# Loading each adjacency chunk with two DMAs of 512 KB in place of one of 1 MB

## The chip, the core and the metric

The kernel runs on one core of a Trainium2 chip. The metric is the device time of one execution in microseconds (us). Before the change it is 1039.83 us, the median of three runs (1037.52 to 1042.48).

## What is computed

One graph layer over N = 8192 nodes with F = 128 features, all in float32. `adj` is an 8192 x 8192 matrix (256 MB) that is read from memory.

```
degree = sum(adj, axis=1)                       # row sums
d_is   = degree ** -0.5
out    = (d_is[:, None] * adj * d_is[None, :]) @ (x @ weight)
result = layernorm(x + out, axis=-1)            # no scale, no bias, eps 1e-5
```

A row of `out` needs all of `x @ weight`, each of its rows scaled by its own `d_is`. So a column block of `adj` can be multiplied only when the row sums of the row block with the same number are complete.

## The kernel before

The matrix is cut into 16 x 16 blocks of 512 x 512 (`S` = 16, `C` = 512, 1 MB each). The kernel goes through 16 columns k = 0..15. In column k, TensorE multiplies the 16 blocks of that column, one after the other, with the scaled support of row block k (`scaled`). A block that is loaded for this is called a chunk: [128 partitions, B = 4, 512], 8 KB in each partition, laid out so that TensorE contracts over the column index. Each product of a chunk is folded by VectorE (DVE) into an accumulator in SBUF (`fold`, L780), or stays in PSUM for four row blocks ("resident"). From column 7 on some chunks are split by ScalarE (ACT) and DVE into a high and a low part, half a chunk at a time, and multiplied in a cheaper form (`hi`, `lo`).

Before column k can start, the degree of row block k must be known. It comes from two sources:

- Chunks near the diagonal. Row block r has its first three or four blocks, from the diagonal on, loaded ahead into the `cache` (8 slots, "kept"), and DVE adds them up (L751, L759, L731); the chunks of earlier columns that lie in row r are added as they come by in the stream.
- The far blocks of row r, right of those, are read a second time in the natural layout, in pieces of 512 KB (4 KB in each partition) or, for the first block where it is alone, 256 KB (2 KB in each partition). ACT sums a piece in one instruction (L569). Four buffers (`natural`) hold these pieces. The first piece of row r + 1 waits on ACT until DVE has reduced the sums of row r (`far_reduced`, L803).

Then TensorE sums over the partitions (L650), DVE forms the degree (L810), GpSimd (POOL) the power -0.5 (L538), and ACT the scaled support (L581). For column k + 1 this stands in TensorE's order after the chunk at position 13 of column k (`prepare`).

Two DMA queues feed this. SP's queue (q1 in the profile) carries the chunks: a ring of 6 slots (`stream`, L488) for those used once, and the cache (L495). Their order is the list `LOADS`, built in code; a load waits on SP until its slot is free (TensorE has multiplied the chunk there, and DVE has summed it, where it is summed). ACT's queue (q10) carries the natural pieces (L558); a new piece is issued when ACT begins to sum an earlier one. Both queues run on the same 16 DMA engines.

The order of the work on DVE and ACT is made ahead of the run by a planner (`plan`). It goes through all tasks with an assumed time for each, and lets the two queues take turns on the DMA in packets of a fixed size. Only the order that it returns is used.

Of the kernel before, what the change touches and what calls it, by code (L numbers as in the profile page):

```python
# [18 lines left out]
H = 2  # L19
EPS = 1e-5  # L20

RING = 6
KEPT_SLOTS = 8
NATURAL = 4
FAR_W = 2
# [128 lines left out]
def plan():  # L154
# [55 lines left out]
    for k in range(S):  # L210
        for pos in range(S):
# [3 lines left out]
            at = 16.0 * k + pos  # L215
# [46 lines left out]
    busy, events, now, turn_of = set(), [], 0.0, 0  # L262
    sent = {"SP": deque(), "FAR": deque()}
    next_in = {engine: 0 for engine in queues}
    while True:
        for engine in ready:
            while ready[engine] and engine not in busy:
                if engine in queues:
                    at = next_in[engine]
                    name = queues[engine][at] if at < len(queues[engine]) else None  # L270
                    if name not in ready[engine]:
                        break
                    next_in[engine] += 1
                else:
                    name = min(ready[engine], key=lambda name: tasks[name][3])
                ready[engine].remove(name)
                order[engine].append(name)
                if engine in sent:
                    sent[engine].append([name, tasks[name][1]])
                elif engine == "none":  # L280
                    events.append((now, name, "seen"))
                else:
                    busy.add(engine)
                    events.append((now + tasks[name][1], name, "end"))
        if "DMA" not in busy and (sent["SP"] or sent["FAR"]):
            turn_of += 1
            queue = sent["SP"] if (turn_of % 2 or not sent["FAR"]) and sent["SP"] else sent["FAR"]
            queue[0][1] -= 0.0625
            busy.add("DMA")
            events.append((now + 0.0625 * 2.47, queue.popleft()[0] if queue[0][1] < 1e-6 else None, "moved"))  # L290
        if not events:
            break
        event = min(events, key=lambda event: event[0])
        events.remove(event)
        now, name, what = event
        if what == "moved":
            busy.remove("DMA")
            if name:
                events.append((now + 2.0, name, "seen"))
        elif what == "end":  # L300
            busy.remove(tasks[name][0])
            events.append((now + tasks[name][4], name, "seen"))
        else:
            for other in after[name]:
                waits[other] -= 1
                if not waits[other]:
                    ready[tasks[other][0]].append(other)
    assert not any(waits.values())
    return order["DVE"], order["ACT"], now


VECTOR, SCALAR, _ = plan()
SUMS = [work[1:] for work in VECTOR if work[0] == "sum"]
SUM_AT = {load: n for n, load in enumerate(SUMS)}


def row_of(load):
    kind, a, b = load
    return ROWS[a][b] if kind == "stream" else a
# [9 lines left out]
def gnn_layernorm(nc, adj_t, adj_n, x_t, x_n, weight, out):  # L329
    with ExitStack() as ctx:  # L330
        def sb(name, shape, kind=F32):
            return ctx.enter_context(nc.sbuf_tensor(name, shape, kind))
# [4 lines left out]
        def sem(name):  # L337
            return ctx.enter_context(nc.semaphore(name))


        stream = sb("stream", [P, RING, B, C])
        cache = sb("cache", [P, KEPT_SLOTS, B, C])
# [33 lines left out]
        def row_acc(r):  # L376
            if r < 8:
                return row_acc_old[:, r, :]
            return row_acc_mid[:, r - 8, :] if r < 12 else row_acc_new[:, r - 12, :]
# [24 lines left out]
        stream_loaded = [sem(f"stream_loaded{i}") for i in range(RING)]  # L404
        kept_loaded = [sem(f"kept_loaded{i}") for i in range(KEPT_SLOTS)]
# [35 lines left out]
        def multiplied(k, pos):  # L441
            return S * k + pos + 1

        def chunk_in(k, pos):

            if pos < CACHED[k]:
                at, turn_there, _ = KEPT_AT[ROWS[k][pos], k]
                return cache[:, at, :, :], kept_loaded[at], 16 * (turn_there + 1)
            q = RING_AT["stream", k, pos]
            return stream[:, q % RING, :, :], stream_loaded[q % RING], 16 * (q // RING + 1)  # L450

        def wait_half_used(engine, k, pos, h):

# [16 lines left out]
        @block.sync  # L470
        def _(sp):
            sp.dma_start(w_sb[:, :], weight).then_inc(weight_loaded, 16)

            def load_xt(r):
                if r > 0:
                    sp.wait_ge(support_ready, r)
                sp.dma_start(xt[:, :], x_t[r]).then_inc(xt_loaded, 16)

            def load_ringed(q):
                if q >= RING:  # L480
                    before = RINGED[q - RING]
                    if before in SUM_AT:
                        sp.wait_ge(pair_done, SUM_AT[before] + 1)
                    if before[0] == "stream":
                        sp.wait_ge(chunk_multiplied, multiplied(before[1], before[2]))
                kind, a, b = RINGED[q]
                block_t = adj_t[a, ROWS[a][b]] if kind == "stream" else adj_t[b, a]
                sp.dma_start(stream[:, q % RING, :, :], block_t).then_inc(stream_loaded[q % RING], 16)  # L488

            def load_kept(r, j):  # L490
                at, _, before = KEPT_AT[r, j]
                if before is not None:
                    row, k = before
                    sp.wait_ge(chunk_multiplied, multiplied(k, ROWS[k].index(row)))
                sp.dma_start(cache[:, at, :, :], adj_t[j, r]).then_inc(kept_loaded[at], 16)  # L495

            def load_x_res(g):
                sp.wait_ge(chunk_multiplied, idle_after)
                sp.dma_start(cache[:, idle[g], :, :], x_n[g]).then_inc(xres_loaded[g], 16)

            def store(p):
                sp.wait_ge(result_ready, B * (p + 1))
                sp.dma_start(out[ROWS[LAST][p]], result[:, p % RESULTS, :, :])\
                    .then_inc(stored[p % RESULTS], 16)

            load_xt(0)
            for load in LOADS:
                kind, a, b = load
                if kind == "stream" and b == S // 2 and a < LAST:
                    load_xt(a + 1)  # L510
                if kind == "stream" and a == S - 2 and b >= S - XG:
                    load_x_res(b - (S - XG))
                if kind == "kept":
                    load_kept(a, b)
                else:
                    load_ringed(RING_AT[load])
                if kind == "stream" and a == LAST and b - RING - 4 >= 0:
                    store(b - RING - 4)
            for p in range(S - RING - 4, S):
                store(p)  # L520
            for i in range(RESULTS):
                sp.wait_ge(stored[i], 16 * (S // RESULTS))
# [194 lines left out]
        def _(dve):  # L717
# [19 lines left out]
            def sum_chunk(load):  # L737
                n, r = SUM_AT[load], row_of(load)
                first, last = FIRST_SUM[r] == load, LAST_SUM[r] == load
                kind, a, b = load  # L740
                if kind == "kept":
                    at, turn_there, _ = KEPT_AT[a, b]
                    chunk = cache[:, at, :, :]
                    dve.wait_ge(kept_loaded[at], 16 * (turn_there + 1))
                else:
                    q = RING_AT[load]
                    chunk = stream[:, q % RING, :, :]
                    dve.wait_ge(stream_loaded[q % RING], 16 * (q // RING + 1))
                if n:
                    dve.wait_ge(quad_done, n)  # L750
                nc.vector.tensor_tensor(pair_sum[:, :, :], chunk[:, 0:2, :], chunk[:, 2:4, :],  # L751
                                        ALU.add).then_inc(pair_done, 1)
                if added[0]:
                    dve.wait_ge(row_added, added[0])
                add_row()
                dve.wait_ge(pair_done, n + 1)
                if added[0]:
                    dve.wait_ge(row_added, added[0])
                nc.vector.tensor_tensor(row_acc(r) if first else quad_sum[:, :],  # L759
                                        pair_sum[:, 0, :], pair_sum[:, 1, :],  # L760
                                        ALU.add).then_inc(quad_done, 1)
                if not first:
                    waiting.append((n, r, last))
                if last:
                    add_row()
# [122 lines left out]
```

## Time and profile before

| | |
|---|---|
| median of three runs | 1039.83 us |
| the profiled execution | 1037.25 us, its span 1035.2 us |
| TensorE (PE) busy | 899.4 us, 87% of the span |
| DVE, ACT busy | 732.1 us (71%), 357.8 us (35%) |
| moved by DMA | 370.79 MB, mean 358 GB/s |
| SP's queue q1, ACT's queue q10 | 287.39 MB, 82.85 MB |
| chunks: ring, cache | 211 and 51 DMAs of 1 MB, median 9.0 and 9.5 us to landing |
| natural pieces | 132 of 512 KB, 52 of 256 KB, median 11.1 and 8.4 us to landing |

The page cuts the span into 40 slices of 25.9 us. In the slices of the first half nearly every DMA digit is a 9; TensorE has low digits in the first three slices and some others among the first fourteen, and is at 9 nearly throughout after that. The mean rate of the DMA falls in the second half.

### The profile page before, as it was taken

What the parts mean: (1) busy time and instruction counts of PE and PEld (TensorE: products, weight loads), DVE (VectorE), ACT (ScalarE), POOL (GpSimd) and SP (SyncE); (2) the same over time, 40 slices, a digit from 0 to 9 for tenths busy, and PEclk for the clock granted to TensorE, in tenths of its full rate; (3) what the DMA queues carried; (4) which work ended last, traced back from release to release, by engine and by line L of the source; (5) the groups of instructions that cost most, each with busy time, mean ns of one, the idle gap of its engine ahead of it and who ended that gap; (6) DMA issues with size and microseconds to landing.
All of it is one profiled execution on the core that took longest, in us unless ns stands there. A gap on an engine that the chain in (4) does not pass through costs nothing.

```text
span 1035.2 us, 8728 instructions
## 1 busy us (share of the span) xinstructions
PE 899.4 (87%) x2596; PEld 469.9 (45%) x2596; DVE 732.1 (71%) x1083; ACT 357.8 (35%) x624; POOL 44.2 (4%) x40
## 2 busy tenths in 40 slices
PE   0059779579998699999999999899999999999995
PEld 0024334234444244443445455455556665666452
DVE  4447578368975588757696877787868876867575
ACT  2343333343232432323052423323322443444243
POOL 0000000000000000000000000000000000000122
PEclk9999989879999799999999999999999999999998
DMA  9999999989999999999999989997969797859581
GB/s 371 418 382 414 417 414 417 414 315 401 414 416 417 393 383 414 418 414 416 401 371 414 378 354 352 348 341 307 356 235 368 255 352 294 334 212 423 194 319 73
DMA packets 69598, 370.79 MB, mean 358 GB/s; under 512 B 7728, under 2 KB 7856, under 8 KB 35504
## 3 DMA queue, kind: packets, MB, share of 16 engines
q1 hardware_dynamic: 43056, 287.39, 69.9%
q10 hardware_dynamic: 26496, 82.85, 20.7%
q8 instruction: 21, 0.34, 0.1%
q14 instruction: 25, 0.20, 0.1%
HBM read 366.02 MB, written 4.19 MB: 358 GB/s over the span
## 4 chain that ended last, share of the span: by engine, by line
PE 52%; DMA 39%; DVE 4%; issue 2%; ACT 1%; POOL 0%; ACTq 0%; DVEq 0%; SPq 0%
DMA natural<-adj_n 32%; PE prod L672 29%; PE resident L672 8%; DMA stream<-adj_t 6%; PE prod L686 4%; PE prod L690 3%; PE prod L688 3%; DVE lo L796 1%; PE resident L686 1%; PE resident L690 1%; PE resident L688 1%; PE support L643 1%; DMA cache<-adj_t 1%; PE deg_ps L650 1%; DVE pair_sum L751 1%
## 5 line engine op out<-in xcount | busy, mean ns | idle before, releaser
L672 PE MATMUL prod<-stream,scaled 128*128 128x512 f32 x928 | 408.2, 593 | 2.5 <-DVE out_acc L780 2.0
L569 ACT ACTIVATE natural<-natural 128x1024 f32<-128x1024 f32 (+1 forms) x184 | 172.0, 935 | 399.9 <-DMA natural<-adj_n 333.3
L672 PEld LDWEIGHTS prod<-stream,scaled 128*128 128x128 f32 x928 | 174.4, 190 | 207.6 <-issue 201.9
L672 PE MATMUL prod<-cache,scaled 128*128 128x512 f32 x264 | 126.9, 635 | 63.5 <-ACT scaled L581 60.3
L751 DVE TENSOR_TENSOR pair_sum<-stream 128x1024 f32<-128x1024 f32 x126 | 153.8, 1221 | 37.2 <-DMA stream<-adj_t 34.9
L780 DVE TENSOR_TENSOR out_acc<-prod,out_acc 128x512 f32<-128x512 f32 x168 | 115.4, 688 | 74.4 <-PE prod L672 63.5
L672 PE MATMUL resident<-stream,scaled 128*128 128x512 f32 x344 | 153.0, 595 | 4.1 <-DMA stream<-adj_t 4.1
L596 ACT ACTIVATE hi<-stream 128x1024 fp32r<-128x1024 f32 x92 | 97.0, 1058 | 146.2 <-PE prod L690 80.6
L796 DVE TENSOR_TENSOR lo<-stream,hi 128x1024 fp32r<-128x1024 f32 x92 | 110.1, 1219 | 28.7 <-ACT hi L596 28.7
L759 DVE TENSOR_TENSOR quad_sum<-pair_sum 128x512 f32<-128x512 f32 x161 | 111.5, 692 | 17.2 <-DVE row_acc_old L731 0.5
L672 PEld LDWEIGHTS prod<-cache,scaled 128*128 128x128 f32 x264 | 52.9, 204 | 134.5 <-issue 65.6
L672 PEld LDWEIGHTS resident<-stream,scaled 128*128 128x128 f32 x344 | 64.9, 191 | 81.3 <-issue 73.8
L751 DVE TENSOR_TENSOR pair_sum<-cache 128x1024 f32<-128x1024 f32 x51 | 62.2, 1220 | 41.6 <-DMA cache<-adj_t 41.0
L686 PE MATMUL prod<-hi,s_hi 128*128 128x512 f32 x172 | 76.8, 447 | 8.2 <-DVE lo L796 5.6
L690 PE MATMUL prod<-lo,s_hi 128*128 128x512 f32 x172 | 68.2, 396 | 0.0
L688 PE MATMUL prod<-hi,s_lo 128*128 128x512 f32 x172 | 67.7, 393 | 0.0
L538 POOL TENSOR_TENSOR d_is<-degree,minus_half 128x4 f32<-128x4 f32 x16 | 27.3, 1708 | 925.2 <-DVE degree L810 776.3
L803 DVE TENSOR_REDUCE far_sum<-far_parts 128x4 f32<-128x16 f32 (+5 forms) x13 | 2.1, 163 | 63.2 <-ACT natural L569 63.2
L650 PE MATMUL deg_ps<-ones,row_parts 128*128 128x1 f32 x128 | 16.2, 248 | 34.7 <-DVE row_parts L731 34.7
L686 PEld LDWEIGHTS prod<-hi,s_hi 128*128 128x128 f32 x172 | 32.3, 188 | 24.7 <-issue 6.8
L731 DVE TENSOR_TENSOR row_acc_new<-row_acc_new,quad_sum 128x512 f32<-128x512 f32 x55 | 37.7, 685 | 0.0
L688 PEld LDWEIGHTS prod<-hi,s_lo 128*128 128x128 f32 x172 | 32.3, 188 | 11.1 <-issue 4.2
(52 smaller groups left out, 547.4 us busy)
## 6 DMA issues: line engine op xcount, KB each, us to landing
stream<-adj_t SPq DMA_DIRECT2D x211, 1024.0 KB, 9.0
natural<-adj_n ACTq DMA_DIRECT2D x132, 512.0 KB, 11.1
cache<-adj_t SPq DMA_DIRECT2D x51, 1024.0 KB, 9.5
natural<-adj_n ACTq DMA_DIRECT2D x52, 256.0 KB, 8.4
xt<-x_t SPq DMA_DIRECT2D x16, 256.0 KB, 6.4
cache<-x_n SPq DMA_DIRECT2D x4, 1024.0 KB, 10.9
out<-cache SPq DMA_DIRECT2D x16, 256.0 KB, 3.9
w_sb<-weight SPq DMA_DIRECT2D x1, 64.0 KB, 3.3
```

What stands on the lines that cost most here:

```text
L538: nc.gpsimd.tensor_tensor(d_is[:, r, :], degree[:, :], minus_half[:, :], ALU.pow)\
L569: nc.scalar.activation(piece, piece, ACT.Copy, accum_out=far_parts[:, b, n // B:n // B + 1])\
L596: nc.scalar.activation(hi[HALF_AT[k, pos, h][1]][:, :, :], chunk[:, h * H:h * H + H, :], ACT.Copy).then_inc(hi_ready, 1)
L672: ins = nc.tensor.matmul(target, scaled[:, k % 2, b, :], chunk[:, b, :], start=begin and b == 0, stop=end and b == B - 1)
L686: nc.tensor.matmul(target, s_hi[:, b, :], hi[at][:, c, :], start=begin and b == 0, stop=False)
L688: nc.tensor.matmul(target, s_lo[:, b, :], hi[at][:, c, :], start=False, stop=False)
L690: ins = nc.tensor.matmul(target, s_hi[:, b, :], lo[at][:, c, :], start=False, stop=end and b == B - 1)
L731: ins = nc.vector.tensor_tensor(row_parts[:, :] if last else row_acc(r), row_acc(r), quad_sum[:, :], ALU.add)
L751: nc.vector.tensor_tensor(pair_sum[:, :, :], chunk[:, 0:2, :], chunk[:, 2:4, :], ALU.add).then_inc(pair_done, 1)
L759: nc.vector.tensor_tensor(row_acc(r) if first else quad_sum[:, :], pair_sum[:, 0, :], pair_sum[:, 1, :], ALU.add).then_inc(quad_done, 1)
L780: ins = nc.vector.tensor_tensor(target, prod[:, n % ROTATING, :], acc, ALU.add)
L796: nc.vector.tensor_tensor(lo[at][:, :, :], chunk[:, h * H:h * H + H, :], hi[at][:, :, :].bitcast(F32), ALU.subtract)\
```

## The change

Each chunk is loaded by two DMAs, one for each half of its 4 x 512 columns: 512 KB each, 4 KB in each partition. Both add 16 to the semaphore of the slot, and whoever reads the chunk waits for both (the counts double). The planner's packet on SP's queue is halved, that on ACT's queue is given by its row's size (half of what it was, too), and the assumed time of a packet goes with its size.

```
-            queue[0][1] -= 0.0625
+            packet = 0.0625 / H if queue is sent["SP"] else 0.0625 * FAR_W / 4
+            queue[0][1] -= packet
             busy.add("DMA")
-            events.append((now + 0.0625 * 2.47, queue.popleft()[0] if queue[0][1] < 1e-6 else None, "moved"))
+            events.append((now + packet * 2.47, queue.popleft()[0] if queue[0][1] < 1e-6 else None, "moved"))
...
-                return cache[:, at, :, :], kept_loaded[at], 16 * (turn_there + 1)
+                return cache[:, at, :, :], kept_loaded[at], H * 16 * (turn_there + 1)
             q = RING_AT["stream", k, pos]
-            return stream[:, q % RING, :, :], stream_loaded[q % RING], 16 * (q // RING + 1)
+            return stream[:, q % RING, :, :], stream_loaded[q % RING], H * 16 * (q // RING + 1)
...
-                sp.dma_start(stream[:, q % RING, :, :], block_t).then_inc(stream_loaded[q % RING], 16)
+                for h in range(H):
+                    sp.dma_start(stream[:, q % RING, h * H:h * H + H, :], block_t[:, h * H:h * H + H, :])\
+                        .then_inc(stream_loaded[q % RING], 16)
...
-                sp.dma_start(cache[:, at, :, :], adj_t[j, r]).then_inc(kept_loaded[at], 16)
+                for h in range(H):
+                    sp.dma_start(cache[:, at, h * H:h * H + H, :], adj_t[j, r, :, h * H:h * H + H, :])\
+                        .then_inc(kept_loaded[at], 16)
```

DVE's two waits in `sum_chunk` take the same doubled counts.

On SP, at the start of the program, the queue before holds one instruction for each chunk: three kept ones of row 0, twelve of the ring (the first six of them serve only row 0's sums), two kept ones of row 1.

```order
L495 DMA cache<-adj_t 128x2048 x3
L488 DMA stream<-adj_t 128x2048 x12
L495 DMA cache<-adj_t 128x2048 x2
L488 DMA stream<-adj_t 128x2048
L477 DMA xt<-x_t 128x512
```

In the changed kernel the same place reads:

```order
L499 DMA cache<-adj_t 128x1024 x6
L490 DMA stream<-adj_t 128x1024 x24
L499 DMA cache<-adj_t 128x1024 x4
L490 DMA stream<-adj_t 128x1024 x2
L478 DMA xt<-x_t 128x512
```

The order of the chunks is the same, each stands as two instructions of half the size, and so it is through the whole queue.

On DVE, in column 2, the planner's order before puts a fold (`out_acc<-prod,out_acc`) ahead of the second step of a chunk's sum:

```order
L751 TENSOR_TENSOR pair_sum<-stream 128x1024
L731 TENSOR_TENSOR row_acc_old<-row_acc_old,quad_sum 128x512
L759 TENSOR_TENSOR quad_sum<-pair_sum 128x512
L780 TENSOR_TENSOR out_acc<-prod,out_acc 128x512
L751 TENSOR_TENSOR pair_sum<-stream 128x1024
L731 TENSOR_TENSOR row_acc_old<-row_acc_old,quad_sum 128x512
L759 TENSOR_TENSOR quad_sum<-pair_sum 128x512
L780 TENSOR_TENSOR out_acc<-prod,out_acc 128x512
```

In the changed kernel:

```order
L756 TENSOR_TENSOR pair_sum<-stream 128x1024
L736 TENSOR_TENSOR row_acc_old<-row_acc_old,quad_sum 128x512
L764 TENSOR_TENSOR quad_sum<-pair_sum 128x512
L756 TENSOR_TENSOR pair_sum<-stream 128x1024
L736 TENSOR_TENSOR row_acc_old<-row_acc_old,quad_sum 128x512
L764 TENSOR_TENSOR quad_sum<-pair_sum 128x512
L785 TENSOR_TENSOR out_acc<-prod,out_acc 128x512 x2
L756 TENSOR_TENSOR pair_sum<-stream 128x1024
```

One fold stands one chunk's sum later, next to the fold that follows it. There are seven such places among DVE's 878 rows; the orders of ACT and TensorE are unchanged.

## Rows read from the trace of the kernel before

**Rows 1.** The page's 40 slices: busy tenths, granted clock, DMA, rate.
```profile
PE   0059779579998699999999999899999999999995
PEclk9999989879999799999999999999999999999998
DMA  9999999989999999999999989997969797859581
GB/s 371 418 382 414 417 414 417 414 315 401 414 416 417 393 383 414 418 414 416 401 371 414 378 354 352 348 341 307 356 235 368 255 352 294 334 212 423 194 319 73
```

**Rows 2.** Waits of PE, 0 to 360 us: us in total, times, longest.
```profile
PE prod L672 <- ACT scaled L581: 60.3, 5, 19.4
PE deg_ps L650 <- DVE row_parts L731: 34.7, 2, 34.3
...
PE resident L672 <- DMA stream<-adj_t: 4.1, 3, 2.7
```

**Rows 3.** Waits of PE, 360 to 520 us.
```profile
PE prod L672 <- DVE out_acc L780: 2.0, 1, 2.0
PE prod L672 <- DMA stream<-adj_t: 0.4, 1, 0.4
```

**Rows 4.** PE's timeline: start, us, what, [idle before]; where columns 0, 1, 2, 4 start.
```profile
63.19 6.10 PE L672 MATMUL prod<-cache,scaled 128*128 128x512 f32 x8 [19.38 <-ACT scaled L581]
...
135.52 9.21 PE L672 MATMUL prod<-cache,scaled 128*128 128x512 f32 x16 [9.99 <-ACT scaled L581]
...
213.91 12.71 PE L672 MATMUL prod<-cache,scaled 128*128 128x512 f32 x24 [19.32 <-ACT scaled L581]
...
345.45 5.49 PE L672 MATMUL prod<-cache,scaled 128*128 128x512 f32 x6 [11.40 <-ACT scaled L581]
```

**Rows 5.** DVE's timeline: row 0's chunk sums complete, then its far sums.
```profile
41.20 0.69 DVE L731 TENSOR_TENSOR row_parts<-row_acc_old,quad_sum 128x512 f32<-128x512 f32 x1
59.37 0.17 DVE L803 TENSOR_REDUCE far_sum<-far_parts 128x4 f32<-128x16 f32 x1 [17.49 <-ACT natural L569]
```

**Rows 6.** DMA queues, 28 to 56 us: packets, MB, share of 16 engines.
```profile
DMA packets 2130, 11.68 MB, mean 417 GB/s; under 512 B 227, under 2 KB 227, under 8 KB 1182
...
q1 hardware_dynamic: 1063, 7.77, 67.1%
q10 hardware_dynamic: 1067, 3.91, 34.5%
```

**Rows 7.** DMA queues, 604 to 624 us, SP's queue alone.
```profile
DMA packets 1164, 8.49 MB, mean 424 GB/s; under 512 B 128, under 2 KB 128, under 8 KB 128
...
q1 hardware_dynamic: 1164, 8.49, 101.2%
```

**Rows 8.** DMA queues, 0 to 511 us.
```profile
DMA packets 41397, 206.00 MB, mean 403 GB/s; under 512 B 4589, under 2 KB 4717, under 8 KB 25069
```

**Rows 9.** PE's timeline: column 7 starts.
```profile
522.79 7.03 PE L672 MATMUL prod<-cache,scaled 128*128 128x512 f32 x16
```

**Rows 10.** The chain of waits after 500 us: start, us; its five DMA pieces.
```profile
504.08 9.10 DMA stream<-adj_t
...
635.92 8.89 DMA stream<-adj_t
...
822.87 6.37 DMA stream<-adj_t
...
856.83 8.12 DMA cache<-adj_t
...
959.70 8.28 DMA stream<-adj_t
```

**Rows 11.** SP's issues of ring loads: duration ns min/median/max.
```profile
L488 SPq DMA_DIRECT2D stream<-adj_t x211: 327/328/599, 3.3 to 999.2; - x106
```

**Rows 12.** DMA queues, 66 to 72 us, natural pieces alone.
```profile
DMA packets 671, 2.17 MB, mean 362 GB/s; under 512 B 83, under 2 KB 83, under 8 KB 670
```

**Rows 13.** Stretches: start:end, length, PE, PEld, DVE, ACT, POOL busy, PEclk, DMA share, GB/s.
```profile
120.00:135.00 15.00, 5.53 (x13) 2.09 (x11) 3.01 (x5) 5.04 (x13) 1.96 (x1) 0.82 1.02 415
...
175.00:215.00 40.00, 20.68 (x60) 9.97 (x59) 18.80 (x25) 15.65 (x33) 1.96 (x1) 0.78 0.95 373
...
684.00:740.00 56.00, 54.73 (x182) 31.59 (x180) 43.84 (x55) 15.97 (x24) 1.96 (x1) 1.00 0.86 326
```

More of the change, by code:

```diff
@@ L743, in sum_chunk @@
                     chunk = cache[:, at, :, :]
-                    dve.wait_ge(kept_loaded[at], 16 * (turn_there + 1))
+                    dve.wait_ge(kept_loaded[at], H * 16 * (turn_there + 1))
                 else:
@@ L747, in sum_chunk @@
                     chunk = stream[:, q % RING, :, :]
-                    dve.wait_ge(stream_loaded[q % RING], 16 * (q // RING + 1))
+                    dve.wait_ge(stream_loaded[q % RING], H * 16 * (q // RING + 1))
                 if n:
```

## The prediction

> **What bounds the kernel now.** I read the page's 40 slices first. Up to about 510 us the DMA is at 9 tenths or more almost without a break, and TensorE has low digits at its start and around slices 4, 7 and 13 [rows 1]. So two resources are scarce in the first half, and the second half is TensorE's: 684 to 740 us has 54.7 of 56 us busy at 326 GB/s [rows 13].
>
> Then TensorE's waits. Up to 360 us it waits 60.3 us for `scaled`, 34.7 us for row 0's sums, and only 4.1 us for a chunk [rows 2]; from 360 to 520 us it waits 2.4 us in all [rows 3]. The starts of columns 0, 1, 2 and 4 come after idle times of 19.4, 10.0, 19.3 and 11.4 us, each released by `scaled` [rows 4]. What was late for column 0 can be seen on DVE: the chunk sums of row 0 end at 41.9 us, then DVE stands for 17.5 us until ACT has summed the last far piece, at 59.4 [rows 5]. The natural pieces are late, the chunks are early.
>
> The queues say why. From 28 to 56 us both queues are full, and q1 and q10 have 1063 and 1067 packets: the engines serve them one row for one row. A row is 8 KB on q1 and 4 KB on q10, so q1 gets 7.77 MB and q10 3.91, 277 and 140 GB/s [rows 6].
>
> Last, how near the first half is to what the DMA can do. I counted from the code what must have landed before column 7 can run: 126 chunks (28 kept, 6 for row 0 alone, 92 streamed; 132.1 MB), 66 far blocks of 1 MB (69.2 MB), 2.2 MB of x and the weight, 203.5 MB in all. At 417 GB/s [rows 6] that is 488 us. The trace has moved 206.0 MB by 511 us [rows 8]: 2.5 MB (6 us) that are not yet needed, and 17 us at which the engines did not move at that rate, about 3 of them at the start. Column 7 starts at 522.8 [rows 9], 12 us later. So 488 + 6 + 17 + 12 = 523.
>
> **The change part by part.**
>
> *The turns.* With 4 KB rows on both queues one turn each moves equal bytes. A natural piece then gets 3 MB where it had 2, a chunk 3 where it had 4. That is the large part of the change, and by itself it moves no byte less. It decides which bytes come first.
>
> *The cost of a row.* Alone on the DMA, q1 took 101.2% of 16 engines' 20 us for 8.49 MB, which is 1036 rows of 8 KB: 313 ns each, with the completion writes in it [rows 7]. A 4 KB row of q10 took 34.5% of 16 times 28 us for 955 rows, 162 ns [rows 6]. Two of these are 324 ns, 11 ns more; at 8 rows per engine a chunk costs 0.09 us more. From below: in that same mixed stretch a q1 row took 317 ns, which leaves 7 ns, 0.055 us. From above: 424 GB/s for q1 alone against 417 for the mixture, two thirds of it in 8 KB rows, give 404 for 4 KB rows alone, and 0.12 us a chunk. Cheaper than before it can't be by these rows, since the bytes are the same. I take 0.09, measured packet by packet: 126 x 0.09 = 11 us up to column 7 (7 to 15), and 136 x 0.09 = 12 us of DMA time after it.
>
> *SP's issues.* 262 more issues of about 0.33 us [rows 11] are 86 us on a queue that does nothing but issue and wait. The second half's issue lies beside the first half's 1.3 us of transfer: nothing, unless a slot is late and the DMA empty, then 0.33 us at most for that chunk.
>
> *The doubled waits* come due at the second half's landing, which is where the whole chunk landed before. *The planner*: seven folds or sums change places with a neighbour on DVE; the largest is one chunk's sum, while PE waited for folds 2.0 us in 360 to 520 us [rows 3]. I put it at nothing, plus or minus 1.
>
> *Row 0.* It needs 9.8 MB by q1 and 7.3 MB by q10, 17.1 MB. Before, q1 is ready at 42 and q10 at 59. Sharing equally, both end near 17.1 MB / 404 GB/s + 3 = 45 us; 4 us for the last sums (as before: 9.8 MB at 277 is 35, + 3, and the sums end at 42), 2 for the sums over partitions, and 3.8 from the far sum to the first multiplication (59.4 to 63.2, rows 4 and 5): column 0 starts at 55, 8 us earlier. This is no gain of 8 us at the end. The DMA is full before and after; the 8 us shrink what SP has fetched ahead by then.
>
> *The later columns.* Far sums that took 140 GB/s get 202 (4 KB per 324 ns on 16 engines), so the waits for `scaled` of columns 1, 2 and 4 go. Late next is the stream: while far pieces run, a chunk comes each 5.2 us, where TensorE needs 3.5 (two chunks in 7.03, rows 9). TensorE then waits for chunks, 1.7 us at a time, and the ring runs empty; when the far pieces of the row are in, ACT waits for `far_reduced` and SP has the DMA alone, 2.6 us a chunk. So the gain is only what the DMA no longer idles, and what is no longer fetched too early. The 17 us lie where SP stood with a full ring and the pieces alone, in four buffers, could not fill the DMA: 362 GB/s [rows 12], 373 over 175 to 215 us [rows 13]. I expect 17 to become 7.5 (3 at the start), and 6 to become 4, nearly 3 of it the next row's first four pieces, which are always fetched. The 12 us behind the last byte come down to 7.5: 2 to land and 3.5 for the last chunk are the least, since a starved TensorE has no two chunks in store. Sum: 488 + 11 + 4 + 7.5 + 7.5 = 518, 5 us before 522.8.
>
> *The second half.* TensorE leads, and the DMA has room for 12 us. But four pieces of the chain there are single loads, 8.9 + 6.4 + 8.1 + 8.3 = 31.7 us [rows 10]; 3.6% of that (0.09 in 2.5) is 1.1, with a late issue 1.5 us.
>
> Sum: -5 + 1.5 = -3.5 us on the profiled 1037.25 (its span is 1035.2, 2.05 around it). That run is 2.6 under the median; on 1039.83 it gives 1036.
>
> Two rules of the Trainium skill speak against this, both in "DMA: Bandwidth & Descriptors". Section "SWDGE vs HWDGE vs iDMA" says a packet is preferably at most 4096 B and is where an engine changes between queues. By that the queues would already share byte for byte; the 1:1 packets and 2:1 bytes of [rows 6] say that a turn here is a whole 8 KB row. It is the third rival below. "Rules for kernel authors" asks for at least 1 MiB per DMA; by it each load would lose rate. The natural pieces of 512 KB show how far that could go, and it is the fourth.
>
> **The rivals.**
>
> *Slower: the wait only changes its name.* Place: the stream in columns 1 to 6. DVE works in order; a sum that waits for a kept chunk holds back folds, TensorE's two rotating PSUM buffers then hold TensorE, and the ring's slots are freed late. If so the DMA idles as before and the row cost is paid in full: +11 + 1.5, 1052, or 1046 with 7 for 11 and some of the idle back. It decides where idle, early and tail together stay over 24 of the 35 us. For it: PE has no slack in 360 to 520 us [rows 3]. Against it: up to 360 us PE waited only 4.1 us for chunks [rows 2].
>
> *Faster by more.* No idle but the 3 us at the start, tail at its least: 488 + 11 + 4 + 3 + 5.5 = 511.5, -11, with the lower row cost -15: 1025 to 1030, say 1027. For it: the granted clock was 0.82 and 0.78 (a mean of 1.2 and 2.4 GHz) around the two idle times at 125 and 195 us [rows 13], and those idle times go. Against it: the bytes.
>
> *The turn is of bytes, the shares stay.* Then only the cost: 1037.25 + 12.5 on the profiled run, 1052 on the median.
>
> *Loads of 512 KB lose rate.* At 362 in place of 424 GB/s [rows 12, 7] a chunk takes 0.42 us more, 126 of them 53 us: 1092. Against it: in that stretch only four pieces could be under way, SP has six slots.
>
> **How the numbers follow.** Forecast 1036 with its own range 1030 to 1042: 0.51. Slower by the stream: 0.20. Faster by more: 0.19. Shares stay: 0.07. Rate lost: 0.03. 0.5% of 1039.83 is 5.2 us, about what can be told from no change. Faster by over that (below 1034.6): 0.15 of the forecast and all of the second, 0.34. Slower (above 1045): 0.15 of the first rival, and the last two, 0.25. Within: 0.41. For 8 in 10 the range runs from 1025, the lower row cost with no idle, to 1051, which takes in most of the slower case.
>
> **What would show it.** Right: equal bytes of q1 and q10 in a stretch where both are full, about 200 GB/s each; column 0 at 55 to 56 us; the wait for `scaled` after it near nothing, and waits of PE for `stream` of tens of us in its place; rows of q1 at 160 to 165 ns; 0 to 511 us with a mean above 403 GB/s less its share of smaller rows; column 7 at 514 to 522. Wrong: q1 with twice q10's bytes; holes in the DMA digits before 500 us as before; column 7 after 526; a loss in the second half of more than 4 us.

## The result

The changed kernel takes 1054.01 us (median; 1050.97 to 1056.31) against 1040.34 for the kernel before: a ratio of 1.0131 with a 95% interval of 1.0095 to 1.0167. Forecast were 1036 us, range 1025 to 1051: the result lies above the range, and the time moved the other way. The profiled execution took 1050.97 us, its span is 1049.0, against 1035.2 before: 13.8 us to account for.

The page's slices of the changed kernel, to set beside [rows 1]:

```profile
PE   0086897897997999998999999899989999999895
PEclk9999998998999999999999999899999999999898
DMA  9999999999999999998999899897979797969492
GB/s 358 408 408 409 407 409 409 407 408 408 408 408 407 409 408 407 407 408 334 350 394 408 328 395 365 287 332 297 358 257 362 257 351 254 332 215 414 167 313 77
```

The holes in the DMA's rate at slices 8, 13 and 14 (the first slice is slice 0) are gone: 17 slices stand at 407 to 409 without a break. The full rate itself is lower, 408 where it was 417, and a new hole stands at slices 18 and 19. In the second half the two rows of rates look alike.

Where both queues are full (20 to 40 us) they now have equal packets and equal bytes, where [rows 6] had two to one:

```profile
DMA packets 2242, 8.19 MB, mean 409 GB/s; under 512 B 243, under 2 KB 243, under 8 KB 2242
...
q10 hardware_dynamic: 1124, 4.13, 51.5%
q1 hardware_dynamic: 1118, 4.06, 51.2%
```

TensorE's waits up to 360 us, which answer to [rows 2] (us in total, times, longest):

```profile
PE deg_ps L655 <- DVE row_parts L736: 43.8, 1, 43.8
PE prod L677 <- DMA stream<-adj_t: 24.8, 8, 6.6
PE resident L677 <- DMA stream<-adj_t: 11.2, 7, 3.1
...
PE prod L677 <- ACT scaled L586: 3.5, 1, 3.5
PE prod L677 <- DVE out_acc L785: 2.9, 3, 1.4
```

The wait for `scaled` fell from 60.3 to 3.5 us, and 36 us of waits for stream chunks took its place. The starts of columns 0, 1, 2, 4 and 7 on TensorE, against 63.19, 135.52, 213.91, 345.45 [rows 4] and 522.79 [rows 9]:

```profile
56.98 5.95 PE L677 MATMUL prod<-cache,scaled 128*128 128x512 f32 x8 [3.51 <-ACT scaled L586]
...
133.63 7.03 PE L677 MATMUL prod<-cache,scaled 128*128 128x512 f32 x16
...
208.13 10.46 PE L677 MATMUL prod<-cache,scaled 128*128 128x512 f32 x24
...
341.91 8.32 PE L677 MATMUL prod<-cache,scaled 128*128 128x512 f32 x19
...
525.67 7.03 PE L677 MATMUL prod<-cache,scaled 128*128 128x512 f32 x16
```

So the change leads by 6.2, 1.9, 5.8 and 3.5 us, and is 2.9 us behind when column 7 starts. From there to the end it takes 1049.0 - 525.67 = 523.3 us, before 1035.2 - 522.79 = 512.4. Of the 13.8 us, 2.9 come up to column 7 and 10.9 behind it.

**What happens in columns 4 to 6.** From the start of column 4 to that of column 7 the change takes 183.8 us, before 177.3. TensorE from 360 to 520 us waits for folds on DVE, 9.3 us where it was 2.0 [rows 3]:

```profile
PE prod L677 <- DVE out_acc L785: 9.3, 7, 3.4
```

The additional 7.3 us are about what these columns lost. DVE's timeline in column 6 shows what the folds stand behind (start, us, what, [idle before]):

```profile
470.52 1.23 DVE L756 TENSOR_TENSOR pair_sum<-stream 128x1024 f32<-128x1024 f32 x1 [1.90 <-DMA stream<-adj_t]
...
477.60 1.23 DVE L756 TENSOR_TENSOR pair_sum<-stream 128x1024 f32<-128x1024 f32 x1 [3.86 <-DMA stream<-adj_t]
...
480.14 1.28 DVE L785 TENSOR_TENSOR out_acc<-prod,out_acc 128x512 f32<-128x512 f32 x2
```

TensorE goes on when the fold of 480.14 has run:

```profile
480.88 19.13 PE L677 MATMUL prod<-stream,scaled 128*128 128x512 f32 x40 [3.38 <-DVE out_acc L785]
```

SP's waits from 440 to 500 us have one of 16.6 us for TensorE, and the DMA nearly stops between 484 and 487 us (start:end, length, PE, PEld, DVE, ACT, POOL busy, PEclk, DMA share, GB/s):

```profile
SPq L486 <- PE prod L677: 21.6, 4, 16.6
```

```profile
480.00:491.00 11.00, 10.12 (x20) 4.45 (x21) 8.31 (x12) 1.15 (x2) 0.00 (x0) 0.84 0.68 245
```

A chunk's sum waits for its chunk, the fold behind it waits in DVE's order, TensorE has no free PSUM buffer, and SP's next load waits for TensorE. This is the circle of the prediction's first rival. The hole in the DMA has a second part: before, SP waited up to 12.9 us at the same place, while TensorE went through the cached chunks, and the natural pieces kept the DMA at 414 GB/s from 480 to 491 us. In the change these pieces have come earlier; ACT ends the last of them at 481.9 us, and sums the next one only at 520.5, after `far_reduced`. The hole itself did not delay column 7: from 480.88 us to its start TensorE runs without a break.

**What happens behind column 7.** The chain of waits after 520 us has seven single loads on it, where [rows 10] had four (start, us):

```profile
639.44 10.31 DMA stream<-adj_t
...
669.53 7.28 DMA cache<-adj_t
...
697.53 6.72 DMA stream<-adj_t
...
759.50 6.41 DMA cache<-adj_t
...
834.16 9.06 DMA cache<-adj_t
...
864.96 8.15 DMA cache<-adj_t
...
969.43 10.60 DMA stream<-adj_t
```

That is 58.5 us against 31.7. In column 9, which became 4.6 us longer (57.0 to 61.5 us between the powers of its degree and the next), DVE's sums wait for them:

```profile
649.78 1.22 DVE L756 TENSOR_TENSOR pair_sum<-stream 128x1024 f32<-128x1024 f32 x1 [3.14 <-DMA stream<-adj_t]
...
676.84 1.23 DVE L756 TENSOR_TENSOR pair_sum<-cache 128x1024 f32<-128x1024 f32 x1 [6.30 <-DMA cache<-adj_t]
```

These loads are issued late, when a slot comes free, and DVE and ACT wait for them at once: the time from issue to landing is on the path, whatever room the DMA has on average.

### The profile page after: what moved, and what is told of

Read it like the earlier page. It is cut to its first block, busy times and chain, and to the rows that moved or that the text cites. A ratio compares the mean times of both kernels' runs of the same rounds, so it can differ in the third digit from the quotient of the medians.

```text
span 1049.0 us, 8990 instructions
## 1 busy us (share of the span) xinstructions
PE 913.5 (87%) x2596; PEld 472.6 (45%) x2596; DVE 732.3 (70%) x1083; ACT 357.6 (34%) x624; POOL 43.2 (4%) x40
## 4 chain that ended last, share of the span: by engine, by line
PE 61%; DMA 26%; DVE 5%; SPq 3%; issue 3%; ACT 1%; POOL 0%; DVEq 0%; ACTq 0%; POOLq 0%
PE prod L677 31%; DMA stream<-adj_t 20%; PE resident L677 14%; DMA cache<-adj_t 7%; PE prod L691 3%; PE prod L695 3%; PE prod L693 3%; SPq L490 2%; PE deg_ps L655 1%; DVE lo L801 1%; PE support L648 1%; PE resident L691 1%; PE resident L695 1%; PE resident L693 1%; DVE out_acc L785 1%
## 5 line engine op out<-in xcount | busy, mean ns | idle before, releaser
L677 PE MATMUL prod<-stream,scaled 128*128 128x512 f32 x928 | 422.8, 607 | 35.1 <-DMA stream<-adj_t 24.8
L677 PEld LDWEIGHTS prod<-stream,scaled 128*128 128x128 f32 x928 | 176.7, 194 | 252.6 <-issue 226.8
L677 PE MATMUL resident<-stream,scaled 128*128 128x512 f32 x344 | 157.3, 608 | 11.2 <-DMA stream<-adj_t 11.2
L677 PE MATMUL prod<-cache,scaled 128*128 128x512 f32 x264 | 118.8, 603 | 8.1 <-ACT scaled L586 3.5
L677 PEld LDWEIGHTS prod<-cache,scaled 128*128 128x128 f32 x264 | 50.6, 193 | 72.7 <-issue 63.5
L601 ACT ACTIVATE hi<-cache 128x1024 fp32r<-128x1024 f32 x22 | 22.8, 1053 | 50.6 <-DVE row_parts L736 27.7
```

The costliest lines, as they stand in the source:

```text
L601: nc.scalar.activation(hi[HALF_AT[k, pos, h][1]][:, :, :], chunk[:, h * H:h * H + H, :], ACT.Copy).then_inc(hi_ready, 1)
L677: ins = nc.tensor.matmul(target, scaled[:, k % 2, b, :], chunk[:, b, :], start=begin and b == 0, stop=end and b == B - 1)
```

## The experiments

The edits below are cut to the lines that matter; the counts on the semaphores follow them. Three explanations stood against each other. *Row*: rows of 4 KB cost the DMA time, or their equal turns make the stream late. *Count*: the second issue and completion of each chunk cost it. *Layout* (added after the first four runs): a half that is read as 4 KB out of each 8 KB is slower than one that lies in one piece.

**e_two8k: two DMAs, 8 KB rows.**

```
-  sp.dma_start(stream[:, q % RING, h * H:h * H + H, :], block_t[:, h * H:h * H + H, :])
+  sp.dma_start(stream[h * 64:h * 64 + 64, q % RING, :, :], block_t[h * 64:h * 64 + 64])
```

(the cache likewise, the planner as before).

> Two DMAs for each chunk as in the change, but cut by partitions (64 each), so every row stays 8 KB: the count of DMAs doubles, the row size, the turns of the two queues and the planner are those of before. If the count of issues and completions costs the time (theory count), about 1054 us, like the change. If the 4 KB rows do, by their own time (theory row) or by the equal turns (theory turn), 1038 to 1042, like before.

1635.5 us, ratio 1.5639 (1.5567 to 1.5710). Neither theory was tested: the loads into 64 partitions were slow for a reason of their own. With both queues full (100 to 140 us) the DMA moved 245 GB/s at full busy share:

```profile
DMA packets 2107, 9.80 MB, mean 245 GB/s; under 512 B 313, under 2 KB 313, under 8 KB 1375
...
q1 hardware_dynamic: 1052, 6.24, 66.1%
```

66.1% of 16 x 40 us for 762 rows of 8 KB is 555 ns a row, where it was 317 beside a full second queue [rows 6] and 313 alone [rows 7].

**e_one4k: one DMA, 4 KB rows.** On the host the two halves of each chunk are laid one behind the other; the load takes 4 KB from each.

```
-  sp.dma_start(stream[:, q % RING, :, :], block_t)
+  sp.dma_start(stream[:, q % RING, :, :].rearrange("p (h b) c -> p h (b c)", h=H),
+               block_t.rearrange("h p b c -> p h (b c)"))
```

> One DMA of 1 MB for each chunk, its rows of 4 KB (the chunk's halves lie apart in memory): the row size and the turns of the change, the count of DMAs of before. Theory row and theory turn: 1050 to 1055, q1 and q10 with equal bytes where both are full. Theory count: 1038 to 1042, or less where the turns help.

1043.45 us, ratio 1.0020 (0.9997 to 1.0044). With the row size and the turns of the change, 85% of its loss are gone (0.20% are left of 1.31). Row was expected to keep 1050 or more and falls as the main cause; what is left is the second DMA or the layout, which this kernel changes both.

**e_far2k: turns of two to one again, with rows of 4 and 2 KB.**

```
-  act.dma_start(natural[:, z % NATURAL, 0:blocks * C], adj_n[r, first // FAR_W, b, :, at:at + blocks * C])
+  for c in range(blocks):
+      act.dma_start(natural[:, z % NATURAL, c * C:c * C + C],
+                    adj_n[r, first // FAR_W, b, :, at + c * C:at + c * C + C])
```

> The changed kernel with ACT's natural pieces loaded in rows of 2 KB (one DMA for each block): the queues share 2 to 1 again, as before the change, while the rows are half as long as before on both queues. Theory row: no better than the change, 1054 to 1065, since the rows' own cost is paid on both queues and the idle times of before return. Theory turn: back near 1040 to 1046, as the stream comes early again; column 7 then starts near 523 to 530 and the second half loses less than 4 us.

1074.76 us, ratio 1.0320 (1.0290 to 1.0351), further off than either expectation. TensorE waits 73.8 us for `scaled` in all, and column 7 starts at 543.9 us. The turns of two to one thus do not give the loss back, as the theory of the turns expected; they cost more. How much of these 20 us comes from the turns is not shown, since the natural rows of 2 KB and ACT's second issue for each piece came with them.

**e_plan: the planner's packets of before.**

```
-            packet = 0.0625 / H if queue is sent["SP"] else 0.0625 * FAR_W / 4
+            packet = 0.0625
```

> The changed kernel with the planner's packets of before, so the orders of before on DVE: all theories expect 1052 to 1056, like the change; if the seven exchanged places on DVE are the cause, 1040 to 1046.

1054.35 us, 1.0127 (1.0098 to 1.0156): the order of DVE is not the cause.

**e_two4k_apart: the change, its halves each in one piece in memory.**

```
-  block_t[:, h * H:h * H + H, :]
+  block_t[h]          # adj_t laid out as [S, S, H, P, B // H, C] on the host
```

> Two DMAs of 4 KB rows for each chunk as in the change, each from 512 KB that lie in one piece in memory, as in e_one4k, so that it differs from e_one4k by the count of DMAs alone and from the change by the layout alone. If the second DMA costs the time (theory count): 1051 to 1056. If reading each half with a stride of 8 KB does (theory layout): 1040 to 1046.

1046.5 us, ratio 1.0065 (1.0038 to 1.0091). Half of the loss is gone by the layout alone. Between this and e_one4k, which differ by the second DMA, the intervals overlap by a little (1.0038 to 1.0044).

**e_early and e_late: pairs in one half of the program only.** `in_parts(load)` gives 2 or 1 for a load, and the counts on the semaphores are added up from it.

```
+def early(load):
+    kind, a, b = load
+    return kind == "extra" or a <= (6 if kind == "stream" else 7)
+def in_parts(load):
+    return H if early(load) else 1          # e_late: not early(load)
```

> Pairs of 512 KB for what is needed up to the start of column 7 only, 1 MB after that. If the pairs cost their time in the second half, where a load that has just been issued is waited for: 1041 to 1046, column 7 starting near 524 to 526 and what follows as long as before. If the first half's row cost or equal turns leave something behind that costs later: 1050 to 1055.

> The reverse: 1 MB up to the start of column 7, pairs after. If the pairs cost their time in the second half: 1047 to 1052, column 7 starting near 521 to 524 as before and 8 to 10 us lost after it. If not: 1040 to 1043.

e_early: 1042.07 us, ratio 1.0013 (0.9987 to 1.0040). e_late: 1050.85, ratio 1.0095 (1.0063 to 1.0126). Both times came out as expected where the loss lies behind the start of column 7.

**e_far8k: nearly equal turns with 8 KB rows.**

```
-NATURAL = 4
-FAR_W = 2
+NATURAL = 2
+FAR_W = 4
```

> The kernel before with the natural pieces up to four blocks wide (rows of up to 8 KB, 1 MB, two buffers in place of four): nearly equal turns without 4 KB rows. If equal turns are worth the idle time of the DMA that the change took away, without the row cost: column 7 starts near 512 to 518 and the time is 1028 to 1036. If two buffers cannot keep the pieces coming, or the late stream costs what the idle time gives back: 1040 to 1050.

1148.44 us, ratio 1.1038 (1.0985 to 1.1092), far outside both expectations. Two buffers do not keep the pieces coming (12.45 MB by q1 and 4.43 by q10 from 20 to 60 us), so the turns were not equal, and the question it was made for stays open. It shows what late pieces can cost:

```profile
PE prod L672 <- ACT scaled L581: 144.3, 9, 27.9
```

**e_alone: the loads by themselves.** Five loops of eight loads on SP ahead of everything else, each load or pair waiting for the landing of the last; nothing of the kernel is left out.

```
+  block_t = adj_t[n, 15 - n]                                           # L476: a whole chunk
+  block_t[:, 0:H, :], block_t[:, H:B, :]                               # L481, L482: the change's pair
+  halves = adj_t[n, 13 - n].rearrange("p (h b) c -> (p h) b c", h=H)   # L487, L488: pair in one piece each
+  block_t[:, 0:H, :]                                                   # L493: one half out of 8 KB rows
+  halves[0:P]                                                          # L498: one half in one piece
```

> The kernel before, with 40 loads ahead of it that SP issues one case at a time, each waiting for the landing of the last with nothing else on the DMA: 8 times a chunk in one DMA of 8 KB rows, 8 times in the change's two halves (4 KB out of each 8 KB), 8 times in two halves that lie in one piece each, 8 single halves of the first kind, 8 of the second. The 1 MB that is left out of the whole does not matter; the kernel's own time is longer by the loads. If a half out of 8 KB rows is slower by itself (theory layout): it lands 0.3 us or more after one that lies in one piece. If only the second issue counts: the two kinds of halves land alike, and a pair 0.4 to 0.6 us after a whole chunk.

Issues by line, and under each the time from issue to landing:

```profile
L476 SPq DMA_DIRECT2D stream<-adj_t x8: 328/328/388, 0.7 to 34.0; - x8
...
DMA to landing us min/median/max: 4.7/4.7/4.8
...
L482 SPq DMA_DIRECT2D stream<-adj_t x8: 432/433/433, 39.1 to 74.7; - x8
...
DMA to landing us min/median/max: 4.6/4.7/4.8
...
L488 SPq DMA_DIRECT2D stream<-adj_t x8: 433/433/434, 79.8 to 111.2; - x8
...
DMA to landing us min/median/max: 4.0/4.1/4.2
...
L493 SPq DMA_DIRECT2D stream<-adj_t x8: 327/328/328, 115.4 to 141.0; - x8
...
DMA to landing us min/median/max: 3.4/3.7/3.8
...
L498 SPq DMA_DIRECT2D stream<-adj_t x8: 328/328/328, 144.6 to 166.7; - x8
...
DMA to landing us min/median/max: 3.0/3.1/3.3
```

A half out of 8 KB rows lands after 3.7 us, one in one piece after 3.1. The second half of a pair is issued 0.4 us after the first, so the change's chunk is complete at 5.1 us, a pair in one piece each at 4.5, a whole chunk at 4.7. This is the layout by itself, in eight loads that agree within 0.4 us.

**e_late_apart: e_late with the later columns' halves in one piece each.**

```
+  halves = block_t.rearrange("p (h b) c -> (p h) b c", h=H)
...
+  [(slice(h * H, h * H + H), halves[h * P:h * P + P]) for h in range(H)]
```

Unlike e_late, this kernel tells later loads by the column of their chunk, as e_late_one4k and e_issue do. So ten of the 126 chunks that are needed up to column 7 are already loaded in the new way in e_late_apart and e_late_one4k (eight kept ones of rows 5 to 7 and two that serve only row 0's sums), and eight have their small DMA in e_issue.

> Like e_late (1 MB for columns 0 to 6, pairs after), but the halves of the later columns lie in one piece in memory each. Theory layout: 1041 to 1045, most of e_late's loss gone. Theory count: 1048 to 1053, as e_late.

1046.03 us, ratio 1.0060 (1.0035 to 1.0086), between the two expectations.

**e_to2: pairs up to the start of column 2 only.**

```
-    return kind == "extra" or a <= (6 if kind == "stream" else 7)
+    return kind == "extra" or a <= (1 if kind == "stream" else 2)
```

> Pairs only for what is needed up to the start of column 2, where the change is 9 us ahead; 1 MB after that. If the lead holds through the DMA-bound columns: 1031 to 1036. If it melts as the far pieces fall behind again with turns of 2 to 1: 1037 to 1042, column 7 starting where it does before.

1036.1 us, ratio 0.9964 (0.9941 to 0.9986): the only version that beats both kernels, the one before by 4 us. It falls between the two expectations. Most of the lead melts, but not all of it: the power of degree 2 runs at 201.74 us in place of 210.67, that of degree 7 at 514.97 in place of 518.80, and column 7 starts 4.6 us earlier than before, where the second expectation had none left.

**e_late_one4k and e_issue: the rest.** One takes the second DMA out of e_late_apart, the other adds to the kernel before a DMA of 128 bytes behind each chunk of columns 7 to 15.

```
+  block_t.rearrange("p (h b) c -> (p h) (b c)", h=H).rearrange("(h p) d -> p h d", h=H)     # e_late_one4k
+  sp.dma_start(scratch[0:16, 2 * n:2 * n + 2], weight[0:16, 0:2]).then_inc(extra_done, 16)  # e_issue
```

> Like e_late_apart (1 MB in 8 KB rows for columns 0 to 6), but each later chunk is one DMA of 4 KB rows, in place of two. If the second issue and completion cost what is left (theory count): 1039 to 1043. If the 4 KB rows and the equal turns do (theory row): 1044 to 1048, as e_late_apart.

> The kernel before with a DMA of 128 bytes behind each chunk of columns 7 to 15 on SP's queue, for which nobody waits before the end: the issues of the pairs without their rows. If SP's issue time is on the path where its queue is held up (theory count): 1043 to 1048. If not: 1038 to 1042.

e_late_one4k: 1045.58 us, 1.0053 (1.0033 to 1.0072), as e_late_apart. e_issue: 1041.06, 1.0006 (0.9983 to 1.0029). In columns 7 to 15 the second issue costs nothing that can be measured.

**The runs side by side.** Column 7's start and what follows, from the profiled executions. Each line is one execution, and lies up to 3 us off the median of its kernel:

| | loads up to column 6 | loads after | column 7 starts | to the end |
|---|---|---|---|---|
| before | 8 KB | 8 KB | 522.8 | 512.4 |
| e_issue | 8 KB, 8 small DMAs more | 8 KB, small DMAs more | 525.9 | 513.4 |
| e_to2 | pairs, then 8 KB | 8 KB | 518.2 | 514.2 |
| e_early | pairs | 8 KB | 524.0 | 516.3 |
| e_late_apart | 8 KB but for ten | pairs, one piece each | 526.9 | 515.0 |
| e_two4k_apart | pairs, one piece each | pairs, one piece each | 525.4 | 516.6 |
| e_one4k | 4 KB, one DMA | 4 KB, one DMA | 525.1 | 517.9 |
| e_late_one4k | 8 KB but for ten | 4 KB, one DMA | 526.3 | 517.9 |
| the change | pairs | pairs | 525.7 | 523.3 |
| e_plan | pairs | pairs | 526.1 | 523.8 |
| e_late | 8 KB | pairs | 520.7 | 526.5 |

The start of column 7 spreads over 6 us among the kernels with 8 KB rows, or nearly so, in the first half (520.7 to 526.9), and the pairs' 524.0 to 526.1 lie inside. Behind it there are three groups: 512 to 516 us with 8 KB rows (mean 514.1), 515 to 518 with 4 KB rows from halves in one piece (516.9), 523 to 527 with the change's pairs (524.5). The 7 to 8 us of the layout are well over the spread inside a group; the 3 us of rows and turns are not, since the first two groups overlap. That rows of 4 KB for the later columns cost something is shown by e_late_one4k's ratio (1.0033 to 1.0072); how much of it comes behind column 7 is not.

A steadier sign is how long ACT and DVE wait for chunks after 520 us (ACT's `hi` and DVE's `pair_sum`, added up). It is 50 to 54 us in the four kernels with 8 KB rows there, 56 to 60 in the four with halves in one piece, and 79 to 85 in the three with the change's pairs.

The timed ratios agree on the layout: 1.0131 to 1.0065 is 7 us over the whole program, with intervals that lie just apart. From e_late to e_late_apart it is 4 us, with intervals that overlap; their first halves differ too, by 6 us the other way in these executions. The second DMA is less settled. Behind column 7 it costs nothing (e_late_apart, e_late_one4k, e_issue). Over the whole program e_two4k_apart is 4 to 5 us slower than e_one4k by the ratios; the table does not show this, since it has the fastest of twelve executions of the one and one 1.7 us above the median of the other. A cost of the second DMA up to column 7 is therefore not excluded.

## Why the prediction was wrong

**The turns, right.** Equal bytes, column 0 at 57 us (55 to 56 were named), the waits for `scaled` gone and waits for the stream in their place, all as said. That the queues share row by row holds for DMAs of other sizes too: from 20 to 40 us e_one4k has 1099 and 1093 packets on q1 and q10, with twice as many rows to a DMA on q1. How many rows one turn takes no run shows.

**The cost of a row, right where the DMA is full, wrong where it is not.** Up to column 7 the 203.5 MB take 499 us at the 408 GB/s of the changed kernel's full slices, against 488: 11, as forecast. But 162 ns was read from the natural pieces, whose 512 KB lie in one piece; the change's halves do not, and no load in 4 KB rows before the change was like them (the 256 KB pieces, 2 KB out of each 4 KB, come nearest). When loads follow each other this makes no difference: full slices stand at 407 to 409 GB/s in e_one4k's profile as in the change's. Alone, such a half lands 0.6 us later.

**Idle time and early bytes, right.** Up to 511 us the change had moved 205.24 MB: 1.7 MB early, 4 us as forecast, and 511 - 499 - 4 = 8 us at less than the full rate, where 7.5 were forecast.

**The tail, wrong.** 7.5 us were taken from the last byte to column 7, on the ground that a starved TensorE has no two chunks in store. It took 525.7 - 511 = 15. In columns 4 to 6 TensorE was late by DVE's folds, not by chunks, and the ring filled again. That is the rival's circle, and its price of 7 us: the waits for folds grew by 7.3. All five kernels of the table with 4 KB rows on SP's queue up to column 7 have 7.8 to 9.6 us of these waits from 345 to 520 us, the other six 0 to 2.0. With it the first half is 499 + 4 + 8 + 15 = 526, and the forecast gain of 5 us was a loss of 3 in these two executions. The sum in bytes hides the reason: before, TensorE had 2.4 us of waits in the 177.3 of columns 4 to 6, so any new wait there moves column 7. By e_early, 1.0013 (0.9987 to 1.0040), it is no change: the first half gains nothing that can be measured.

**The second half, wrong, and by far the most.** Named was +1.5 us for four loads on the chain at 3.6% each; it came to 10.9. The step counted the loads that were on the chain before and left the others their room. Alone, the change's pair is complete 0.4 us after a whole chunk, and 0.6 after a pair in one piece each (e_alone); here seven in place of four such loads came on the chain. That number goes with the layout only in part: with 8 KB rows it is three to six (23 to 45 us) in the four kernels of the table, with the change's pairs seven or eight (58 to 68). How 0.6 us for a load grows to 7 or 8 us is argued, not shown: each wait moves DVE's and ACT's next ones. ACT's waits for chunks to split, after 520 us, show the layout's part; first the kernel before, then the change, then e_two4k_apart:

```profile
ACT hi L596 <- DMA stream<-adj_t: 18.2, 6, 4.4
```

```profile
ACT hi L601 <- DMA stream<-adj_t: 37.4, 11, 7.3
```

```profile
ACT hi L601 <- DMA stream<-adj_t: 21.0, 6, 6.1
```

**The rivals.** The slower one named the right circle, and by its own sign it came true: idle, early and tail together are 8 + 4 + 15 = 27, over 24 of the 35 us. That its time (1052) is nearly the measured one is luck: its place was columns 1 to 6, and most of the loss lies behind them. Shares that stay and lost rate of 512 KB loads are refuted by the packets and the 408 GB/s. By the rule of the Trainium skill ("DMA: Bandwidth & Descriptors", "Rules for kernel authors": at least 1 MiB per DMA) the smaller loads should have cost, and the kernel did get slower. But the runs do not put the loss behind column 7 down to the size of a DMA: e_issue, with the issues alone, is at 1.0006, e_late_one4k with whole chunks is no faster than e_late_apart with halves, and two halves in one piece land alone before a whole chunk.

**What stays open.** How much rows and turns cost in the second half (3 us by the table), and how that divides between the two, was not separated. Nor was the second DMA tried alone up to column 7. Why a half out of 8 KB rows lands later when the DMA is otherwise empty, and not when it is full, no run shows.

## What to carry to other kernels

Take the price of a new transfer from rows of the same shape and the same place in memory; a row size alone did not carry over. Where an engine waits for a load that has only just been issued, price the time from issue to landing for each such load, not the room that the DMA has on average, and expect that more loads come on the path. Giving the late queue its turns back can be worth something while it is the late one: the version that does it up to column 2 (e_to2) gained 4 us, the one that does it up to column 7 (e_early) nothing; no other limit was tried.

## What the runs showed of the hardware

- One DMA into 64 partitions moved at about half the rate: 555 ns for an 8 KB row against 313, 245 GB/s in all with full engines. The other queue's 4 KB rows beside it took 266 ns, against 162 before.
- With twice as many rows for the same bytes, SP's issue of a ring load can be held up itself. Before, the longest took 0.6 us [rows 11]; in the change it took 6.5. In these runs it goes with the rows, not with the number of DMAs: the longest took 10.6 us in e_one4k (one DMA, 4 KB rows) 1.4 in e_two8k (two DMAs, 8 KB rows) and 0.9 in e_late, whose pairs come only behind column 7.

```profile
L490 SPq DMA_DIRECT2D stream<-adj_t x422: 327/433/6511, 4.7 to 1013.4; - x141
```

- Two halves in one piece each, issued one after the other, are complete 0.2 us earlier than one DMA of the same 1 MB (4.5 against 4.7 us, alone).
